# Two layer norms applied by VectorE with two column operands instead of by ScalarE

**Profiler page.** The page is one execution under the profiler, slowest core; times in us unless marked ns, Lnnn a source line. Parts: engine busy times, 40 slices in busy tenths (PEclk is TensorE's granted clock), DMA queues, the critical chain, the costliest instruction groups (busy, mean ns, idle before and its releaser), DMA issues.

```text
span 410.0 us, 10768 instructions
## 1 busy us (share of the span) xinstructions
PE 303.0 (74%) x3540; PEld 226.5 (55%) x3548; DVE 236.6 (58%) x588; ACT 190.1 (46%) x406; POOL 209.8 (51%) x275
## 2 busy tenths in 40 slices
PE   4767878787786995897798489564222999999990
PEld 1444635645554762574574365453221998998980
DVE  3641766965964873775686496478351355655540
ACT  1437474673583364365356235241200555656650
POOL 2251352654565555364345435326330488889882
PEclk9898969789798578868758856755555799999997
DMA  6084000002002001100000100100034133323210
GB/s 247 0 311 177 30 2 27 2 2 79 2 2 78 0 0 51 38 0 28 25 2 2 51 2 2 54 2 27 26 96 111 48 94 96 90 89 95 85 58 7
DMA packets 11745, 21.91 MB, mean 53 GB/s; under 512 B 2476, under 2 KB 8624, under 8 KB 11456
## 3 DMA queue, kind: packets, MB, share of 16 engines
q1 hardware_dynamic: 8352, 14.63, 11.0%
q0 software_dynamic: 2784, 6.32, 4.5%
q10 hardware_dynamic: 576, 0.53, 0.5%
HBM read 13.97 MB, written 7.95 MB: 53 GB/s over the span
## 4 chain that ended last, share of the span: by engine, by line
PE 48%; DVE 19%; issue 10%; ACT 9%; POOL 5%; another core or an unknown queue 3%; DMA 3%; SPq 0%; DVEq 0%; ACTq 0%; POOLq 0%
PE so L316 9%; PE d L325 8%; PE d L531 7%; PE so L541 5%; PE d L579 3%; DVE acc L883 3%; POOL rs L1013 2%; ACT kx L783 2%; PE d L681 2%; DVE bn L825 2%; ACT rows L746 2%; PE so L553 2%; DVE pt L890 2%; PE d L613 2%
## 5 line engine op out<-in xcount | busy, mean ns | idle before, releaser
L1073 POOL DMA_INDIRECT routed<-rows,slot x32 | 32.0, 1001 | 44.5 <-issue 22.5
L316 PE MATMUL so<-xt,w1s 128*128 128x128 f32 x312 | 43.8, 285 | 4.6 <-ACT mid L364 3.1
L477 POOL DMA_INDIRECT out<-ob,id_u x39 | 39.1, 1002 | 14.6 <-PE d L308 5.6
L531 PE MATMUL d<-ybd,pack_sb 128*128 128x256 f32 x128 | 45.9, 524 | 0.1
L719 ACT ACTIVATE pr<-pr 128x512 f32<-128x512 f32 x32 | 20.0, 626 | 55.4 <-DVE pr L876 55.4
L325 PE MATMUL d<-pack_sb,mid 128*128 x312 | 42.8, 281 | 0.4 <-issue 0.3
L316 PEld LDWEIGHTS so<-xt,w1s 128*128 128x128 f32 x312 | 39.5, 199 | 6.1 <-ACT mid L364 3.8
L541 PE MATMUL so<-kx,qt 32*32 32x128 f32 x1024 | 42.8, 357 | 0.0
L357 ACT ACTIVATE xt<-d,pack_sb 128x128 f32<-128x128 f32 x39 | 17.8, 458 | 52.3 <-PE d L308 45.3
L325 PEld LDWEIGHTS d<-pack_sb,mid 128*128 128x128 f32 x312 | 38.6, 195 | 1.1 <-issue 0.8
L531 PEld LDWEIGHTS d<-ybd,pack_sb 128*128 128x128 f32 x128 | 32.8, 268 | 11.1 <-issue 3.9
(11 more groups left out here) (144 smaller groups left out, 610.2 us busy)
## 6 DMA issues: line engine op xcount, KB each, us to landing
rin<-routed SPq DMA_DIRECT2D x39, 128.5 KB
pack_sb<-pack SPq DMA_DIRECT2D x1, 4624.0 KB, 14.5
xb<-x_t SPq DMA_DIRECT2D x8, 256.0 KB, 3.0
pack_sb<-pack SPq DMA_DIRECT2D x1, 1096.0 KB, 5.7
routed<-pad SPq DMA_DIRECT2D x5, 128.5 KB
out<-ob,id_u POOLq DMA_INDIRECT x39
pack_sb<-pack SPq DMA_DIRECT2D x1, 574.5 KB, 7.0
routed<-pad ACTq DMA_DIRECT2D x4, 128.5 KB
```

Source lines behind the costliest of these rows:

```text
L316: mm = pe.matmul(so[:, 2 * (k // 3) + u % 2, (k % 3) * P:(k % 3 + 1) * P], w1s[u][:, k * P:(k + 1) * P], xt[u % 2][:, :], start=True, stop ...
L477: pool.indirect_dma_start(out, bass.IndirectOffsetOnAxis(id_u[u][:, 0:1], 0), ob[u][:, :], None, bounds_check=N_TOK - 1, oob_is_err=False) ...
L531: mm = pe.matmul(dn[MIX_BANK[k]][:, u * 256:(u + 1) * 256], col["mix_w"][:, blk * P:(blk + 1) * P], ybd[:, :, :].rearrange("p o b -> p (o ...
L1073: pool.indirect_dma_start(routed, bass.IndirectOffsetOnAxis(slot[:, g:g + 1], 0), rows[:, g, :], None).then_inc(sem["scattered"], 16)
```

**Timings so far.**

- time, median of 3 runs (lowest, highest): 414.29 us (413.85, 416.01)
- the profiled execution's own time: 411.79 us
- its span in the profile: 410.0 us
- PE busy: 303.0 us, 74% of the span
- DVE busy: 236.6 us, 58%
- ACT busy: 190.1 us, 46%
- POOL busy: 209.8 us, 51%
- chain of waits, by engine: PE 48%, DVE 19%, issue 10%, ACT 9%, POOL 5%
- mean granted TensorE clock: 0.789 of full speed

**Reference program.**

```python
def _layernorm(x, g, b):
    mu = jnp.mean(x, axis=-1, keepdims=True)
    var = jnp.var(x, axis=-1, keepdims=True)
    return (x - mu) * jax.lax.rsqrt(var + EPS) * g + b
...
hn = _layernorm(x, ln1_g, ln1_b)
q, k, v = hn @ wq + bq, hn @ wk + bk, hn @ wv + bv        # 16 heads of 8, softmax(q k / sqrt(8)) v
...
x = x + (o @ wo + bo)
hn2 = _layernorm(x, ln2_g, ln2_b).reshape(-1, h)
idx = jnp.argmax(hn2 @ gate_w + gate_b, axis=-1)
...                                                       # the chosen expert of each token, with relu
return x + moe.reshape(b, s, h)
```

**Change tried.** DVE no longer forms the product of mean and rstd. At the two places where it did, it now writes the normed tokens itself, one operation for each group of 128 tokens: subtract the mean (a column), multiply by rstd (a column). The eight ACT operations of an iteration are gone, the waits on `scattered` and on `hn_tr` move from ACT to DVE, and `hn2` and `hn` are signalled by DVE. The tiles `nmr`, `nmr2` and their semaphores are removed.

```diff
@@ ACT, layer norm 2, between the first and the second exponentials
-                if m is not None:
-                    wait(act, "nmr2", m + 1)
-                    wait(act, "scattered", 16 * NG * m)
-                    for g in range(NG):
-                        act.activation(rows[:, g, 0:H], xp[:, g * P:(g + 1) * P], ACT.Identity,
-                                       bias=nmr2[:, g:g + 1], scale=rs2[:, 1, g:g + 1]).then_inc(sem["hn2"], 1)
@@ ACT, layer norm 1, between mix_out(a, 1) and mix_out(a, 2)
-                if n is not None:
-                    wait(act, "nmr1", n + 1)
-                    wait(act, "hn_tr", n)
-                    for g in range(NG):
-                        act.activation(hn[:, g * P:(g + 1) * P], z[:, g * P:(g + 1) * P], ACT.Identity,
-                                       bias=nmr[:, g:g + 1], scale=rs[:, 1, g:g + 1]).then_inc(sem["hn"], 1)
@@ DVE, layer norm 2, between shifted(j, 0) and shifted(j, 1)
                 if m is not None:
                     wait(dve, "rstd2", 2 * (m + 1))
-                    dve.scalar_tensor_tensor(nmr2[:, :], mv2[:, :, 0], -1.0, rs2[:, 1, :], ALU.mult,
-                                             ALU.mult).then_inc(sem["nmr2"], 1)
+                    wait(dve, "scattered", 16 * NG * m)
+                    for g in range(NG):
+                        dve.tensor_scalar(rows[:, g, 0:H], xp[:, g * P:(g + 1) * P], mv2[:, g, 0:1],
+                                          rs2[:, 1, g:g + 1], ALU.subtract, ALU.mult).then_inc(sem["hn2"], 1)
@@ DVE, layer norm 1, between shifted(j, 2) and shifted(j, 3)
                 if n is not None:
                     wait(dve, "rstd1", 2 * (n + 1))
-                    dve.scalar_tensor_tensor(nmr[:, :], mv[:, :, 0], -1.0, rs[:, 1, :], ALU.mult,
-                                             ALU.mult).then_inc(sem["nmr1"], 1)
+                    wait(dve, "hn_tr", n)
+                    for g in range(NG):
+                        dve.tensor_scalar(hn[:, g * P:(g + 1) * P], z[:, g * P:(g + 1) * P], mv[:, g, 0:1],
+                                          rs[:, 1, g:g + 1], ALU.subtract, ALU.mult).then_inc(sem["hn"], 1)
```

More of the change, by code:

```diff
@@ L72, in build @@
             h_mm hs u_mm u_out uv uvs pow2 guard gv q8 y_mm y_out yb2 x1 ybd wb_mm wb_out
-            z_mm x1_tr x1_tok z ln1 rstd1 nmr1 hn hn_tr hn_t qkv_mm q_out kx_out v_out zb
+            z_mm x1_tr x1_tok z ln1 rstd1 hn hn_tr hn_t qkv_mm q_out kx_out v_out zb
             s_mm smax ssub sexp st sums rsum recip rcx pv_mm rt_mm diag0 diag o_t
-            wo_mm xp ln2 rstd2 nmr2 hn2 resid tr2 hn2_t gate_mm pick rank_mm ids slot scattered
+            wo_mm xp ln2 rstd2 hn2 resid tr2 hn2_t gate_mm pick rank_mm ids slot scattered
             sched pads rows_in0 rows_in1 rows_in2 rows_in3 w1_staged t_tr t_xt mid_mm relu_a relu_v out_mm
@@ L127, in build @@
         x1_tok = sb("x1_tok", [P, 2, CHUNK])
-        nmr = sb("nmr", [P, NG])
-        nmr2 = sb("nmr2", [P, NG])
         r_in20 = sb("r_in20", [P, 1])
```

**Effect.** New time over old: 1.0137, so slower.

Over 26 executions of each kernel, taken in turns on the same chips, the changed kernel took 415.32 us median (410.99 to 419.07) and the kernel before 413.65 us median (405.03 to 418.04). The ratio is 1.0137, with a 95% interval of 1.0081 to 1.0194: the change made the kernel slower. The medians of all stand 1.7 us, 0.4%, apart, so the loss is small, between about 0.4% and 1.4%, and its size is not known better than that.

What follows compares the result with a forecast made beforehand. PE was taken to set the pace but stand still for layer norm 2; 1.2 us over some six of eight iterations, less a fifth, gave about 6 us gain and 408.3 us, range 402.5 to 412.5.

Steps and rivals of the forecast that it cites:

- PE's wait for the normed rows of layer norm 2 is worth its time: Before PE's transpose: 3.05 us shortened to 1.7 to 1.8, a gain of about 1.2 us where PE waits.
- PE waits 34.5 us for these rows: Normed rows of layer norm 2, over eight chunks: most of the eight iterations pass a shorter norm on to the end.
- POOL would hold up the first of the four new operations: Layer norm 2 on DVE: the first new operation still waits out POOL's 1.25 us addition.
- all end about 0.5 us later: Layer norm 2's four DVE operations end about 0.5 us after POOL's addition: 1.7 to 1.8 us in place of 3.05.
- 2.3 us each, so the cost is mostly absorbed: DVE's idle ahead of the gate, 13.8 us in six iterations, mostly absorbs about 1 us more work an iteration.
- The strongest way to a slower kernel: DVE delays the scores' shifts and transposes beyond 2.3 us slack, PE waits for softmax: 418 us; chance of slower 0.05.

Runs made afterwards that it cites:

- the spare load: Kernel before plus eight DVE operations per iteration of the changed kernel's form, writing a tile nobody reads: 424.79 us against 412.84, ratio 1.0349.
- the first call: The kernel before, unchanged, 23 executions on the same chip beside the first four follow-up kernels: 412.84 us median.

**Why the prediction was wrong.**

The prediction was 408.3 us, range 402.5 to 412.5; the changed kernel took 415.32 us. The main cause of the loss is DVE's own work: the eight new operations of an iteration put 2.05 us on DVE (236.6 to 253.0 us busy over eight chunks), ahead of the transposes for which PE waits. With the same kind of load put on the kernel before and nothing else changed, 26.1 us of DVE time cost 12.0 us (424.79 against 412.84). Against it stands what PE gained: its wait for the normed rows fell from 16.2 to 9.4 us. With that wait taken away whole, the kernel before gained 8.1 us by the medians (1.0% by the ratio). At the two rates by the medians, and this is an estimate, 16.4 us of DVE time cost 7.5 us and 6.8 us less of PE's wait bring 3.4: a loss of about 4 us, where 1.7 us by the medians and 1.4% (5.7 us) by the ratio were measured. What POOL's hold costs is also shown: with POOL's addition kept away from the new operations, which took 7.5 us of busy time off DVE and also gave PE its rows 1.1 us earlier, the changed kernel went from 1.7 us over the kernel before to 6.1 us under it.

- That PE's wait for the normed rows of layer norm 2 is worth its time was right. With PE transposing the tokens before the norm, the kernel before took 404.76 us instead of 412.84.
- Failed in size: "PE waits 34.5 us for these rows", so that a shorter norm would count in some six of the eight iterations. The 34.5 us in 12 times add the idle of PE's matmuls and of its weight loads. PE's matmuls waited 16.2 us in 6 times: 2.0 to 2.3 us in each of three of the five full iterations, none in the two in which PE had the lower clock, and 0.2, 2.8 and 6.7 us in the last three. In a full iteration with PE at the lower clock there is no wait to shorten.
- That POOL would hold up the first of the four new operations was right: 1302 ns at the longest against 336 at the median. The Trainium skill (SBUF — State Buffer, section "SBUF: two separate sides") states that VectorE and GpSimd share a pair of SBUF ports under an exclusive lock, and that a VectorE operation takes part in it where it runs in a 2-port mode, or where it has two SBUF inputs and the GpSimd operation reads SBUF. The trace agrees for two SBUF inputs: the `nmr2` product of four columns took 1.23 us beside POOL's addition, and the same operation for layer norm 1, with no addition beside it, 0.16 us.
- Failed in size: "all end about 0.5 us later", drawn from 414 ns for one operation of 512 elements. An operation of 128 elements for each partition takes 336 ns, not a quarter of 414. Layer norm 2 took 2.29 us, layer norm 1 1.11 us undisturbed. So the way from DVE's start to PE's transpose was 2.34 us and not 1.7 to 1.8, a gain of 0.7 instead of 1.2 us, and DVE's price was 2.05 us an iteration instead of 1.0. The Trainium skill (VectorE: DVE Perf Modes, section "The TRN2 errata — SBUF-src ops pay a fixed extra latency per instruction") says that operations on SBUF pay a fixed extra time for each instruction and advises tiles of 512 elements or more; the trace agrees, with 1.11 us for 4 x 128 elements against 0.41 for 512 in one operation of the same kind on integers.
- Failed as a step: "2.3 us each, so the cost is mostly absorbed". The 13.8 us of DVE's idle ahead of the gate was a sum over six iterations that are not alike. The row of waits of the kernel before has the longest one as its last number:

```profile
DVE lg L834 <- PE d L637: 13.8, 6, 5.6
```

  Here `lg` is the gate's first DVE operation. The last iteration alone has 5.6 us; the first five have 1.43 to 1.81 us, and the other two none. A load of 2.05 us does not fit into 1.6, even before an earlier PE asks for the same idle. In the changed kernel's first full iteration PE reached the gate 1.26 us sooner after `xp` and DVE its transposes 2.06 us later; PE then stood 1.90 us for them.
- The strongest way to a slower kernel was named in kind ("PE waits for the softmax instead"), at 418 us, and given too small a chance: 0.05 for slower and 0.15 for within 0.5%, and the measured loss is 0.4% by the medians and 1.4% by the ratio.

The change gains only where DVE has the time. In iterations with PE at its full clock, the way from the start of the residual addition `xp`, ahead of layer norm 2, to the gate's first DVE operation was 15.2 to 15.3 us before and 15.7 us after the change; with PE's wait taken away besides, it fell to between 13.7 and 14.8 us in the kernel before and stayed at 15.7 to 15.8 in the changed one. For the whole kernel it is not settled that an earlier PE is worth less under the new load: taking the wait away brought 8.1 us before and about 2.9 after by the medians, but 1.0% and 0.9% by the ratios.

What stays open: how much of the 6.1 us is owed to the change at all, since POOL's order was not turned in the kernel before, where the hold also costs (1.23 us for `nmr2` against 0.16). Also the separate shares of the two norms. Layer norm 2 alone by DVE took 411.67 us and layer norm 1 alone 410.67, beside 412.84 of the kernel before, and neither is told from it by its interval. Nor is the clock's part fully settled. In iterations where PE has the lower clock up to the transpose of the rows, PE sets the pace in both kernels, and the way from `xp` to the gate's first DVE operation took 16.5 to 16.7 us in the changed kernel and 16.9 to 17.0 in the one before; but the profiled execution of the changed kernel had four such iterations in a row and that of before two among five (mean granted clock 0.778 and 0.789). Over many executions that difference is gone: the mean granted clock was 0.786 in 28 executions of the changed kernel, and 0.783 and 0.787 in two sets of 23 of the kernel before. So no lower mean clock shows that would explain the loss. The gains with POOL's hold off and with PE's wait away do go with a higher one (0.795 against 0.787, and 0.794 against 0.783). A straight line of time against mean clock through each kernel's executions gives, at 0.785 for all, an estimate of 411.5 us for the kernel before in both sets, 414.9 changed, 407.5 changed with the hold off, 407.2 before with the wait away and 423.1 before with the spare load: the same order, with smaller gains.

**What to carry to other kernels.**

Before moving work to an engine because it is idle for a while in each iteration, read that idle iteration by iteration and place by place: a sum over several takes in a long wait at the end that no steady iteration has. See also whose idle a row adds up, as a row that counts matmuls and weight loads together gives about twice the engine's wait. Price small operations from a row of their own size, not as a fraction of a large one, and look at what the other engine that can hold it up will start at the same moment; here turning POOL's order in the changed kernel was worth 7.8 us by the medians, more than the change itself lost.

**What the runs showed of the hardware.**

The scatter of the kernel before goes with the granted clock. Over its 23 executions in the first call the time went from 404.93 to 417.0 us, and its correlation with the mean granted clock of TensorE (0.783 on average) was -0.95. In the changed kernel, over 28 executions, it was only -0.60, the times from 410.99 to 419.07. DVE does not get faster when TensorE's clock rises from 1.2 to 2.4 GHz: in the changed kernel DVE began its transposes 13.28 us after `xp` in the iteration with PE's full clock up to the transpose of the rows, and 13.32 to 13.33 us after it in the four with the lower one. That a kernel paced by DVE gains less from a good clock is a reading of this, not shown by a run of its own.

In the profiled execution of the changed kernel the granted clock fell into step with the loop, whose length from `xp` to `xp` was 34.4, 34.3 and 34.1 us there. Busy time by engine and granted clock in stretches that cover, in turn, most of the first and most of the second half of an iteration (columns: stretch, its length, busy us of PE, PEld, DVE, ACT and POOL, then PEclk, DMA share and GB/s), changed kernel:

```profile
133.00:149.00 16.00, 15.75 (x182) 11.31 (x181) 12.59 (x36) 5.06 (x8) 5.74 (x8) 0.52 0.05 16
150.00:166.00 16.00, 11.20 (x176) 7.04 (x176) 9.98 (x23) 8.57 (x14) 10.80 (x9) 0.98 0.09 32
167.00:183.00 16.00, 15.88 (x181) 11.30 (x182) 12.72 (x35) 5.06 (x8) 5.75 (x8) 0.53 0.10 25
184.00:195.00 11.00, 8.46 (x163) 5.52 (x163) 8.56 (x20) 7.78 (x13) 6.50 (x5) 0.96 0.00 0
201.00:217.00 16.00, 15.75 (x181) 11.22 (x182) 12.82 (x36) 5.06 (x8) 5.96 (x9) 0.53 0.01 3
```

The scores, mixes and gate of each iteration, PE's densest part, ran at the lower level, and the part in which PE waits for others at the higher. In the kernel before the third of these stretches stood at 0.74, and its first five iterations went from 31.6 to 35.5 us. Why the two fall into step is not known from these runs.
